# One graph layer with experts: range clears, routing work in the rank waits, later late weights, row codes on GpSimd

**Trace summary.** The page is one execution under the profiler, slowest core; times in us unless marked ns, Lnnn a source line. Parts: engine busy times, 40 slices in busy tenths (PEclk is TensorE's granted clock), DMA queues, the critical chain, the costliest instruction groups (busy, mean ns, idle before and its releaser), DMA issues. The chain is left out here.

```text
span 969.3 us, 22494 instructions
## 1 busy us (share of the span) xinstructions
PE 831.4 (86%) x4937; PEld 694.0 (72%) x4939; DVE 581.9 (60%) x1909; ACT 664.5 (69%) x1857; POOL 542.5 (56%) x574
## 2 busy tenths in 40 slices
PE   4866778979899989998879997854999999999793
PEld 3754656866688766886657885754999999999682
DVE  7889977977698876884444444773233332222184
ACT  2666469998988898887997997632555555555551
POOL 1547767775777777776777770312454545454200
PEclk9987989999999999999997999556999999999997
DMA  7633323332333333332333882913334334344382
GB/s 255 233 120 101 91 88 99 95 105 80 107 100 100 99 105 105 101 102 83 109 105 103 258 256 68 352 51 136 98 106 108 104 108 106 110 103 107 117 269 73
DMA packets 72820, 121.50 MB, mean 125 GB/s; under 512 B 12995, under 2 KB 51031, under 8 KB 72695
## 3 DMA queue, kind: packets, MB, share of 16 engines
q0 software_dynamic: 26160, 71.47, 24.1%
q1 hardware_dynamic: 45677, 47.60, 16.5%
q10 hardware_dynamic: 858, 1.00, 0.3%
HBM read 98.60 MB, written 21.42 MB: 124 GB/s over the span
## 5 line engine op out<-in xcount | busy, mean ns | idle before, releaser
L379 POOL DMA_INDIRECT w_all<-h_table,w_all x392 | 386.3, 985 | 147.6 <-issue 108.5
L960 PE MATMUL bank<-w_all,spread 128*128 x1268 | 329.2, 401 | 54.7 <-ACT spread L450 32.0
L960 PEld LDWEIGHTS bank<-w_all,spread 128*128 128x128 f32 x1268 | 238.7, 197 | 118.3 <-issue 88.5
L450 ACT ACTIVATE spread<-spread,w_all 128x128 f32<-128x128 f32 x634 | 274.3, 479 | 0.4 <-ACT spread L447 0.2
L447 ACT ACTIVATE spread<-node_numbers,w_all 128x128 f32 x634 | 216.6, 388 | 72.8 <-PE bank L960 57.2
L646 DVE TENSOR_TENSOR nodes<-nodes,bank 128x256 f32 x317 | 132.0, 416 | 91.7 <-PE bank L960 66.0
L1190 ACT ACTIVATE tile_work<-bank,b_columns 128x128 f32<-128x128 f32 x256 | 73.0, 368 | 111.5 <-PE bank L1303 102.1
L1290 PEld LDWEIGHTS bank<-tile_work,w_now 128*128 128x128 f32 x1024 | 125.2, 193 | 3.6 <-issue 0.5
L1290 PE MATMUL bank<-tile_work,w_now 128*128 128x128 f32 x1024 | 125.7, 276 | 0.3 <-issue 0.3
L1137 POOL DMA_INDIRECT expert_out<-tile_work,put_row x64 | 62.5, 976 | 105.9 <-DVE tile_work L1483 102.6
L1303 PE MATMUL bank<-w_all,tile_work 128*128 x512 | 120.8, 379 | 0.0
(11 more groups left out here) (215 smaller groups left out, 878.3 us busy)
## 6 DMA issues: line engine op xcount, KB each, us to landing
w_all<-in_L_ffn_w_dram SPq DMA_DIRECT2D x32, 512.0 KB, 5.3
b_now<-in_L_ffn_b_dram SPq DMA_DIRECT2D x64, 128.0 KB, 3.2
h_table<-w_all SPq DMA_DIRECT2D x25, 256.0 KB, 2.2
w_all<-h_table,w_all POOLq DMA_INDIRECT x392
w_all<-expert_out SPq DMA_DIRECT2D x24, 256.0 KB, 4.6
z_rows<-normed_nodes POOLq DMA_DIRECT2D x25, 128.0 KB, 4.9
out_dram<-w_all SPq DMA_DIRECT2D x24, 128.0 KB, 3.2
nodes<-in_x_dram SPq DMA_DIRECT2D x4, 640.0 KB, 7.2
```

The source lines that it names most:

```text
L379: G.indirect_dma_start(m.fetched[:, g_all % RING, h, :], None, m.h_table, bass.IndirectOffsetOnAxis(ap=index[:, k % 2, g, h:h + 1], axis=0 ...
L450: A.activation(to(n), to(n), ACT.Relu, scale=field(2, h), bias=field(1, h)).then_inc(s["spread_made"], 1)
L960: last = T.matmul(pair_tile[J % 3], spread[:, (HALVES[J] - 2 + h) % (2 * RSP), :], m.fetched[:, bass.ds(at, 1), h, :].rearrange("p a d -> ...
```

**Starting point.**

| what | us |
|---|---|
| median of 3 runs (lowest, highest) | 969.23 (968.16, 971.85) |
| the profiled execution's own time | 971.45 |
| its span in the profile | 969.3 |
| routing: VectorE's first and last instruction of it | 602.28 to 662.74 |
| VectorE's logit additions (L1367) start at | 613.25, 622.75, 632.24, 639.64, 647.04 |
| late weights (L1086, four of 512 KB) issued from | 661.18 to 663.20 |
| first gather of rows (L1126) issued at | 662.90 |
| TensorE's first expert transpose (L1281) | 668.66, after 7.51 idle for that gather |
| last VectorE instruction ends at | 958.65 |

**Reference program.**

```python
def _layernorm(x, eps=1e-05):
    m = mean(x); v = var(x)
    return (x - m) / sqrt(v + eps)

def gnn(xn, src, dst, edge_weight, wl, bl, wr, br):      # 50,000 edges, 3125 nodes
    h = xn @ wl
    agg = segment_sum(edge_weight[:, None] * h[dst], src)
    return agg + bl + xn @ wr + br

def moe(z, gate_w, gate_b, w1, b1, w2, b2, gamma, beta):   # 16 experts, 2 per token
    logits = z @ gate_w + gate_b
    vals, idx = top_k(logits, 2)
    share = softmax(vals)
    h = relu(einsum('bsh,ehf->bsef', z, w1) + b1)
    expert_out = einsum('bsef,efh->bseh', h, w2) + b2
    y = z + sum(share * take(expert_out, idx))
    return (y - mean(y)) / sqrt(var(y) + 1e-5) * gamma + beta

def reference(x, ...):
    xn = _layernorm(x)
    x = x + gnn(xn, ...) + mix(xn, ...)       # mix: linear attention, 4 heads of 64
    return x + moe(_layernorm(x), ...)
```

**Change tried.** Phase.clear joins neighbouring semaphore numbers and clears them by ranges. In the routing loop of VectorE, the variances of three batches ahead and the one-hots of the batch before are put between choosing and placing, where VectorE waits for the ranks. The product of one-hots and codes is done by GpSimd for four batches, between its stores of z, and by VectorE for the last one, after all tile one-hots; TensorE's slot matmuls wait batch by batch instead of for all row codes. The last four second-layer weights wait for the first two gathers of rows beside the slots. The ring of gathered rows goes from 6 to 5 tiles, that of outputs from 3 to 4, and the last store of the result is split into its first 48 and its last 5 rows.

```diff
--- before.py
+++ after.py
@@ -178,9 +178,13 @@
 
     def clear(self):
 
-
+        numbers = sorted(used.num for used in self.used)
+        first = numbers[0] if numbers else None
+        for number, following in zip(numbers, numbers[1:] + [None]):
+            if following != number + 1:
+                self.nc.gpsimd.sem_clear(range(first, number + 1))
+                first = following
         for used in self.used:
-            self.nc.gpsimd.sem_clear(used)
             self.nc.release_semaphore(used)
 
     def sems(self, name, n):
@@ -1004,7 +1008,7 @@
                         mix(MIX[J])
 
 
-ZR, YR = 6, 3
+ZR, YR = 5, 4
 BETA_FIRST = 8
 LOADS_AHEAD = 12
 SUMS = 8
@@ -1052,7 +1056,7 @@
         a = Arena(m.W2, NE * FC * D)
         got, gamma = a.cut([NT, 2, D]), a.cut([D])
 
-        names = ("params gamma_in small w2_in eps_ready var_ready rooted link norm_ready z_ready z_stored zT_psum zT_read logit_psum logit_read "
+        names = ("params gamma_in small row_ready pool_codes w2_in eps_ready var_ready rooted link norm_ready z_ready z_stored zT_psum zT_read logit_psum logit_read "
                  "both_ready rank_psum seen_ready rowcode_ready b1_psum b1_ready counts expert_column expert_psum experts_ready "
                  "tilehot_ready slots_psum take_ready put_ready gap_ready gap_exp share_ready "
                  "tile_psum tile_ready w1_staged hT_psum hT_ready y_psum y_ready beta_added "
@@ -1083,6 +1087,8 @@
             for e in range(NE):
                 if e == W2_FIRST:
                     sp.wait_ge(s["slots_psum"], 1)
+                    sp.wait_ge(taken[0], 16)
+                    sp.wait_ge(taken[1], 16)
                 sp.dma_start(m.w2_sb[:, e, :, :], m.w2[e].rearrange("(c p) d -> p c d", p=P)).then_inc(s["w2_in"], 16)
 
             sp.wait_ge(s["experts_ready"], 1)
@@ -1105,18 +1111,36 @@
             for t in range(NT):
                 n = TAIL if t == NT - 1 else P
                 sp.wait_ge(s["result"], t + 1)
+                if t == NT - 1:
+                    even = n - n % 16
+                    sp.dma_start(m.out[t * P + even:t * P + n, :], co[even:n, t % 4, :]).then_inc(s["tail_out"], 16)
+                    n = even
                 sp.dma_start(m.out[t * P:t * P + n, :], co[0:n, t % 4, :]).then_inc(stored[t % 4], 16)
                 if t + LOADS_AHEAD < NT:
                     load(t + LOADS_AHEAD)
             for r in range(4):
                 sp.wait_ge(stored[r], 16 * len(range(r, NT, 4)))
+            sp.wait_ge(s["tail_out"], 16)
 
         @block.gpsimd
         def _(pool):
             G = nc.gpsimd
+
+            def row_codes(i):
+                shape = [P, TB, P, 2]
+                codes = token_code[:, 2 * i * TB:2 * (i + 1) * TB].rearrange("p (t r) -> p t r", r=2)
+                pool.wait_ge(s["row_ready"], i + 1)
+                G.tensor_tensor(rowcode[:, batch(i), :, :], rowcode[:, batch(i), :, :],
+                                codes.unsqueeze(2).to_broadcast(shape), ALU.mult).then_inc(s["pool_codes"], 1)
+
             for t in range(NT):
                 pool.wait_ge(s["z_ready"], t + 1)
                 pool.dma_start(m.z_rows[t * P:(t + 1) * P, :], z_all[:, t, :]).then_inc(s["z_stored"], 16)
+                if t == TB - 1:
+                    pool.wait_ge(s["small"], 16 * 3)
+                    pool.wait_ge(s["params"], 16 * 3)
+                if t % TB == TB - 1 and t >= 2 * TB - 1:
+                    row_codes(t // TB - 1)
             pool.wait_ge(s["z_stored"], 16 * NT)
             pool.wait_ge(s["take_ready"], 1)
             pool.nop(nofuse=True)
@@ -1265,10 +1289,13 @@
             T.matmul(b_n[:, 0:NE], ones_h, seen[:, :], start=True, stop=True).then_inc(s["counts"], 1)
             pe.wait_ge(s["expert_column"], 1)
             T.transpose(b_l[0:1, 0:P], ex_col[:, :], m.ident).then_inc(s["expert_psum"], 1)
-            pe.wait_ge(s["rowcode_ready"], TI)
             for t in range(NT):
                 if t % TB == 0:
                     pe.wait_ge(s["tilehot_ready"], t // TB + 1)
+                    if t // TB == TI - 1:
+                        pe.wait_ge(s["rowcode_ready"], 1)
+                    else:
+                        pe.wait_ge(s["pool_codes"], t // TB + 1)
                 for r in range(2):
                     last = T.matmul(b_slot[:, 0:MT], rowcode[:, t, :, r], tilehot[:, t, :, r], start=(t == 0 and r == 0),
                                     stop=(t == NT - 1 and r == 1))
@@ -1407,20 +1434,26 @@
                 V.tensor_tensor(rowcode[:, batch(i), :, :], rowcode[:, batch(i), :, :],
                                 codes.unsqueeze(2).to_broadcast(shape), ALU.mult).then_inc(s["rowcode_ready"], 1)
 
+            def row_hots(i):
+                shape = [P, TB, P, 2]
+                V.tensor_tensor(rowcode[:, batch(i), :, :], iota2[:, 0:P, :].unsqueeze(1).to_broadcast(shape),
+                                row_h[:, batch(i), :].unsqueeze(2).to_broadcast(shape), ALU.is_equal).then_inc(s["row_ready"], 1)
+
             variances(0)
             factors(0)
             variances(1)
             factors(1)
             dve.wait_ge(s["params"], 16 * 3)
             dve.wait_ge(s["small"], 16 * 3)
+            variances(2)
             for i in range(TI):
-                if i + 2 < TI:
-                    variances(i + 2)
-                if i:
-                    row_codes(i - 1)
                 choose(i)
                 if i + 2 < TI:
                     factors(i + 2)
+                if i + 3 < TI:
+                    variances(i + 3)
+                if i:
+                    row_hots(i - 1)
                 place(i)
 
             dve.wait_ge(s["counts"], 1)
@@ -1443,8 +1476,7 @@
                 shape = [P, TB, MT, 2]
                 V.tensor_tensor(tilehot[:, batch(i), :, :], iota2[:, 0:MT, :].unsqueeze(1).to_broadcast(shape),
                                 tile_h[:, batch(i), :].unsqueeze(2).to_broadcast(shape), ALU.is_equal).then_inc(s["tilehot_ready"], 1)
-                if i == 0:
-                    row_codes(TI - 1)
+            row_codes(TI - 1)
             dve.wait_ge(s["expert_psum"], 1)
             V.tensor_copy(expert_i[0:1, :], b_l[0:1, 0:MT]).then_inc(s["experts_ready"], 1)
```

**Outcome.** Faster: a run takes 1.1% less time than it did.

| what | before, us | after, us |
|---|---|---|
| median (lowest to highest) of 5 runs each | 969.23 (967.41 to 971.85) | 959.41 (956.07 to 961.44) |
| the profiled execution's own time, its span | 971.45, 969.3 | 959.41, 957.2 |

The ratio is 0.9893, with a 95% interval of 0.9865 to 0.9922: 9.8 us faster.

What follows compares the result with a forecast made beforehand. Routing was taken as set by VectorE, and the end by semaphores cleared one by one. From 969.2 us, 7 for routing and 6 for the tail gave 956 us, range 951.5 to 960.5.

Steps and rivals of the forecast that it cites:

- the tail: After VectorE's last work: 7 us read as clearing 89 semaphores one by one; clearing by ranges gives back about 6 us.
- The gap: End of the kernel: data out near 962 us, span ending at 969.3, the 7 us left read as semaphore clears.
- The stores: GpSimd's first store after the edge stage comes only at 608.46, all five in one run, behind 77 clears, some 6 us.
- the routing term: Expert routing, about 602 to 663 us: 8 us off VectorE's chain, counted as 7 us because TensorE would limit rounds.
- the filling of the waits: VectorE's five waits in routing, some 5.8 us together, are filled with variances and one-hots but for about 1 us.
- the hand-over to GpSimd: Routing: four of five row-code multiplications leave VectorE for GpSimd, which only issues stores meanwhile: 3.3 us.
- The rival: GpSimd's multiplications hold VectorE about as long as they save, tail not the clears, weights awaited some 3 us: 972 us; slower 0.02.
- The late weights: After routing: first expert transpose up to 2 us earlier, but first output may then wait for these weights: counted zero.
- The split last store: End of the kernel: splitting the last result store lies off the path, with no gain counted.
- The rings: Rings of gathered rows and outputs: their new sizes lie off the path, with no gain counted.
- TensorE as the next limit: Routing: at a granted clock of 0.50, a round below about 6.5 us would run into TensorE.

**Why the prediction was right in direction and 3 us off.**

The kernel was forecast at 956 us, in a range of 951.5 to 960.5, as 7 us from routing and 6 us from the tail; it took 959.41 us.

**The main cause of the gain is the tail, and the larger part of it was read rightly.** The 10.65 us between VectorE's last instruction and the end of the span became 2.90. With the semaphores cleared one by one again and all else as changed, the tail was 9.13 us and the kernel took 966.57 us, no faster beyond noise than the 967.6 of the kernel before beside it. So clearing the stage's 91 semaphores (89 before) with one instruction gave 6.23 us, some 70 ns for each of the 90 clears saved, where about 6 us were forecast. The prediction rested on two places: a gap at the end that no transfer fills, and five stores that GpSimd made late and in one run behind the first stage's 77 clears, read as some 6 us. The gap bears it out. The stores do so only in part: with clears by ranges the first of them still comes 4.0 us behind VectorE's first instruction, so the single clears delayed it by 2.2 us and not by 6.

**The step that failed is the routing term: 7 us forecast, 1.96 measured.** The prediction took the four multiplications of 0.82 us as gone from VectorE's chain once GpSimd has them, because GpSimd "only issues stores meanwhile". GpSimd needs 2.32 us for each, and starts it just as VectorE goes on to place the batch. VectorE's addition into `seen` (the running count of pairs per expert) meets the product and is held until the product ends: 0.17 us alone, it took 2.20, 1.61, 1.30 and 2.19 us, 6.6 us lost for 3.3 taken over. With the four products on VectorE again, also in the waits for ranks, the addition was back at 0.17 us, routing took 53.94 us instead of 57.89, and the kernel 955.79 us beside 967.6 for the kernel before. Routing was then 5.9 us shorter than the 59.85 of before: the filling of the waits is sound (of 5.8 us, 1.3 are left in the changed kernel and none with the products on VectorE), and the hand-over to GpSimd cost 4 us net. That these 5.9 us lie near the 7 forecast is no support for its sum, which had 3.3 us of products leaving VectorE.

The page "SBUF — State Buffer" of the Trainium skill, section "Who interferes with whom", says that GpSimd shares a pair of ports with VectorE, that whoever comes second there waits for the whole instruction, and that this concerns VectorE instructions with two inputs in SBUF and the two-port modes that copies and casts can run in, but not reductions on this chip. The rows of this case agree: the addition of two SBUF operands took 2.20 us, and with this addition moved to a later place a conversion (float to integer) took 1.49 us, while a reduction and a product with an operand in PSUM stayed at 0.32 us beside the same GpSimd instruction. No row shows which mode the conversion ran in. Whether a hold would have fallen out otherwise had VectorE come first was not tried.

**The rival had the mechanism, without its price.** The prediction's way to the other side was that GpSimd's multiplications hold VectorE up for about as long as they save; they held it for twice as long. Of its two other parts one came, a wait of 3.23 us for weights, though gathered rows that came 2.4 us sooner made up for most of it; the other did not, since the tail was the clears.

**The late weights: zero forecast, +0.8 measured, and of no weight.** The first transpose came 2.4 us sooner after the list of rows, as argued, and the first output waited 3.23 us for weights, as argued; the whole stretch was 16.21 us against 15.41. With the weights issued at once again it was 16.04 us, within the 15.81 to 16.41 of kernels that hold them back, so the order makes no difference that these runs can tell. What the +0.8 is stays open.

**The split last store was put off the path and is on it.** The end of the kernel waits for that store. Stored whole, 53 rows kept the end waiting for 2.3 us; split into 48 and 5 rows, for 0.5, and the tail was 4.60 against 2.90 us. The whole store moved at about 26 GB/s, and the split one reached 174. The page "DMA: Bandwidth & Descriptors" of the Trainium skill, section "Why a DMA increments its semaphore by 16 and not by 1", says that a transfer is spread over the largest number of engines, up to 16, that divides its row count. That would put 53 rows on one engine and 48 on 16; the two rates and landings agree with it, though no view here shows the engines one by one.

**That the time still fell within the range is in part luck.** Routing gave 5 us less than forecast, and the tail 1.75 us more. Almost all of the latter is the split last store (1.7 us), which the prediction put at nothing. Without it the kernel would take about 961.1 us, an estimate from 959.41 and 1.7, and lie above the range.

**The rings were put off the path, and nothing speaks against it.** Their new sizes were not tried alone. From the first expert output to VectorE's last expert sum, the stretch in which they work, it was 233.66 us before and 233.41 after.

**TensorE as the next limit** was rightly seen, at about 6.5 us a batch: with the products back on VectorE, and so the hold gone, it was busy all of a window of 10 us at a granted clock of 0.50, VectorE began to wait for logits again, 0.39 and 0.34 us, and those two batches took 6.4 and 6.1 us.

**What to carry to other kernels.**

Before work goes from VectorE to GpSimd, price it there, and look which VectorE instructions will run beside it: here an addition of two SBUF tiles and a conversion on the critical chain were held to the end of the GpSimd instruction (0.17 us became up to 2.20), and a reduction and a product with an operand in PSUM were not. Work on an idle engine is not free when it takes something that the busy one needs; filling the busy engine's own waits with the same work gained more (routing of 53.94 against 57.89 us). And look at what comes after the last instruction: clearing semaphores one at a time and a last store with an awkward row count were worth 7.9 us together (6.23 and 1.7), more than the rearranged routing at its best (5.9).

**What the runs showed of the hardware that was not expected.**

- A bf16 product of 128x1280 elements, 0.82 us on VectorE, takes 2.32 us on GpSimd, in every round alike.
- VectorE's held instruction shows as one long busy instruction and not as idle time: the addition's row reads 2.20 us with no wait ahead of it. One finds it by a row whose duration changes between rounds, and not by the idle time ahead of rows.
- Clearing one semaphore costs about 70 ns on GpSimd (6.23 us for 90 clears saved at the end).
- TensorE's granted clock stayed at 0.50 of full speed, the 1.2 GHz level, through 10 us in which it was busy all the time (630 to 640 us with the products on VectorE); before that window it had been busy 8.06 of 10 us.
